# Hand-over from attention to experts in a one-layer language-model tower: added rows fetched in one batch, statistics and roundings one item earlier, shared expert's first block behind the gate products

## Chip, cores and metric

One NeuronCore of one Trainium2 chip runs the whole kernel. The metric is the device time in microseconds (us) of one execution; the median of three timed runs stands below. Each engine works through its own list of instructions in order and meets the others only at semaphores: TensorE (PE; its weight loads are the row PEld), VectorE (DVE), ScalarE (ACT), GpSimd (POOL) and SyncE (SP), which here only issues DMAs.

## The reference

```python
h = take(W.T, x)                       # x: (16, 256) ids; h: (16, 256, 256)
h = h + attn(layernorm(h))             # 6 layers of linear attention, on a_0 = layernorm(h)
#   each layer: n = layernorm(a)*gamma + beta;  q, k, v = split(n @ w_qkv)
#   q = softmax over tokens, k = softmax over channels
#   out = q . (k v^T) @ w_out + b_out;  a = a + out
h = h + ffn(layernorm(h))
#   gate = x @ gate_w (8 experts), top 2 of 8, softmax over the two
#   out = sum over chosen experts of w_e * swiglu_e(x)  +  swiglu_shared(x)
```

There are 4096 tokens (32 tiles of 128), width 256 and a hidden width of 512 in each expert.

## The kernel before

**Stages.** First the embedding table is transposed and the rows of the tokens are gathered into `X` (32 tiles, in SBUF). The normalised `X` then goes through attention; the raw rows h0 wait in DRAM (`h0_rows`) and are added afterwards. Attention is 96 items (6 layers of 16 sequences, 2 tiles each), which all engines take in turn by `item_loop`. Every product is done as three float16 products (high·high, high·low, low·high). On PE, turn t does, in this order: `m` of item t (L723; k-v context), `q` and `k` of item t+2, `p` of item t (L741; needs both halves of `MT`, whose low half DVE writes at L1178), `v` of t+2, and `o` of t (L755 and L759). In the last two turns there is no item t+2, so PE has only m, p and o. Two SP transposes per item, `turn_h` and `turn_eq` (L417, L426), bring `hT` and `eqT`.

**The last turns.** POOL runs ahead of the others: it prepares item t+5 in turn t, so its last turn with work is t = 90. It then goes on to `add_h0(g)` (L605): one DMA that adds 512 KB of h0 to four tiles of `X`. There are eight such groups g of four tiles (two items). Each of them passes:

- `add_h0(g)` on POOL, which needs the last layer's items of these tiles;
- `stats_of(g)` on DVE (L1142), which waits for that DMA (L1144); it is put behind a turn by the table `behind`;
- `root(g)` on POOL (L611), `high(g)` on ACT (L952; normalise and round), `low(g)` on POOL (L624);
- `turn_x(g)` on SP (L467): four transposes into `xT`, a ring of three;
- `gates_of(g)` on PE (L762), `choose(g)` on DVE (L1228; top two, mask and weights), `ranks(g)` on PE (L776), `rank(g)` on DVE (L1258; slot numbers), `scatter_x(g)` on POOL (L629; eight indirect DMAs of token rows to the slots of the chosen experts).

Before the change DVE does `stats_of(0)` behind turn 91 up to `stats_of(4)` behind turn 95; ACT does `high(0)` behind turn 92 and `high(1)` behind turn 94.

**The shared expert.** It is done for blocks i of 256 tokens, two to a group: `up_shared(i, half)` (24 matmuls, L831), then on ACT `silu` (L1038), on DVE the product (L1311), on ACT its rounding (L1042), on DVE the rest (L1317), and `down(i)` on PE (L814), which DVE adds to `X` (L1323). Before the change the first block's two halves stand inside PE's turn 95, before and behind `p`. The eight groups are unrolled; the order of calls is written by hand on each engine. Then `tables()` turns the counts into a list of 39 pairs of expert and block, which a loop works through.

Of the kernel before, what the change touches and what calls it, by code (L numbers as in the profile page):

```python
# [14 lines left out]
P = 128  # L15


def tower(nc, x_ids, tok_w, w_qkv, w_out, b_out, gamma, beta, gate_w, ew1, ew2, ew3, sw1, sw2, sw3, out):
    f32, f16, i32 = mybir.dt.float32, mybir.dt.float16, mybir.dt.int32
    ALU = mybir.AluOpType  # L20
# [58 lines left out]
    with ctx:  # L79
        def sb(name, shape, dt, where=ctx):  # L80
            return where.enter_context(nc.sbuf_tensor(name, shape, dt))

        def sem(name):
            return ctx.enter_context(nc.semaphore(name))
# [136 lines left out]
        gap, gexp, gden, prob0 = (sb(n, [P, GT], f32, ffn) for n in ("gap", "gexp", "gden", "prob0"))  # L221
        hot = sb("hot", [P, 2, TOPK, GT, E], f32, ffn)
        spread = sb("spread", [P, TOPK, GT, E], f32, ffn)
# [41 lines left out]
        s_scat = [sem(f"s_scat{i}") for i in range(ROWS)]  # L265
        s_gw, s_gwhi, s_gwlo, s_gate = (sem(n) for n in ("s_gw", "s_gwhi", "s_gwlo", "s_gate"))
        s_padt, s_pad, s_mask, s_rank, s_slot, s_count, s_table, s_texp, s_outinit = (
# [249 lines left out]
        def _(pool):  # L517
# [111 lines left out]
            def scatter_x(g):  # L629

                pool.wait_ge(s_slot, g + 1)
                for t in range(GT):
                    pool.wait_ge(s_h12, max(1, 4 * g - 2) + t)
                    for c in range(TOPK):
                        pool.indirect_dma_start(out=slot_x, in_=xrow[g % ROWS][:, t, :], in_offset=None,
                                                out_offset=bass.IndirectOffsetOnAxis(ap=sloti[:, g % ROWS, c, t:t + 1], axis=0))\
                            .then_inc(s_scat[g % ROWS], 16)

            add_h0(0)
            add_h0(1)  # L640
            root(0)
            add_h0(2)
            root(1)
            low(0)
            add_h0(3)
            root(2)
            add_h0(4)
            root(3)
            low(1)
            add_h0(5)  # L650
            root(4)
            low(2)
            add_h0(6)
            add_h0(7)
            root(5)
            low(3)
# [23 lines left out]
        def _(pe):  # L680
# [36 lines left out]
            def one(t, p, prep):  # L717
                u = t + 2
                if have(t):
# [3 lines left out]
                    product(m_ps, KH, lambda a, k, o: eqT[p][:, a, o, k, :], lambda b, k: khl[:, b, k, :], s_m)  # L723
                if isinstance(t, int) and t == ITEMS - 1:
                    pe.wait_ge(s_xT[0], 16 * GT)
                    for freed in (s_eqlo, s_vlo):
                        pe.wait_ge(freed, ITEMS)
                    up_shared(0, 0)
                if have(u):
# [7 lines left out]
                if have(t):  # L737
# [3 lines left out]
                    product(p_ps, KH, lambda a, k, o: MT[:, a, k, blk(o)], lambda b, k: wview(Wc, b, 3, k, 0, D), s_p)  # L741
                if isinstance(t, int) and t == ITEMS - 1:
                    up_shared(0, 1)
                if have(u):
# [3 lines left out]
                if have(t):  # L748
# [11 lines left out]
                    last.then_inc(s_o, 1)  # L760

            def gates_of(g):  # L762

                pe.wait_ge(s_xT[g % RING], 16 * GT * (g // RING + 1))
                if g == 1:
                    pe.wait_ge(s_x, NB + ITEMS)
                if g >= 2:
                    pe.wait_ge(s_slot, g - 1)
                for t in range(GT):
                    for i, (a, b) in enumerate(PARTS):  # L770
                        for k in range(KH):
                            last = mm(pb[6 + g % 2][:, t * E:(t + 1) * E], xT[g % RING][:, t, a, k, :],  # L772
                                      gwp[:, b, k, :], start=(i == 0 and k == 0), stop=(i == 2 and k == 1))
                last.then_inc(s_gate, 1)
# [59 lines left out]

            item_loop(pe, one, 2)
            pe.wait_ge(s_gwlo, 1)
            for freed in (s_eqlo, s_klo, s_vlo, s_mlo, s_plo):
                pe.wait_ge(freed, ITEMS)
            gates_of(0)
            gates_of(1)  # L840
            up_shared(1, 0)
            ranks(0)
            up_shared(1, 1)
            down(0, 0, E)
            ranks(1)
# [60 lines left out]
        def _(act):  # L906
# [122 lines left out]

            item_loop(act, one, 2, prepare=True, behind={ITEMS - 4: lambda: high(0), ITEMS - 2: lambda: high(1)})  # L1030

# [12 lines left out]
            def share_exp(g):  # L1044

                act.wait_ge(s_gap, g + 1)
                A(gexp[:, :], gap[:, :], ACT.Exp).then_inc(s_gexp, 1)

            gate(0, 0, 0)
            high(2)  # L1050
            share_exp(0)
            gate(0, 0, 1)
            share_exp(1)
            high(3)
            gate(1, 1, 0)
# [21 lines left out]
        def _(dve):  # L1077
# [137 lines left out]

            item_loop(dve, one, AHEAD, behind={ITEMS - 5 + g: partial(stats_of, g) for g in range(5)})
            add(ITEMS - 1)
# [10 lines left out]
            def choose(g):  # L1228
# [3 lines left out]
                dve.wait_ge(s_gate, g + 1)  # L1232
                link(V.tensor_copy(gates[:, :, :], pb[6 + g % 2][:, 0:GT * E].rearrange("p (t e) -> p t e", t=GT)))
                for t in range(GT):
                    last = V.max(top8[:, t, :], gates[:, t, :])
# [11 lines left out]
                for c in range(TOPK):  # L1247
                    last = V.tensor_tensor(hot[:, g % 2, c, :, :], idxf[:, :, c:c + 1].broadcast_to(shape),
                                           iota8f[:, 0:E].unsqueeze(1).broadcast_to(shape), ALU.is_equal)
                link(last)  # L1250
                V.tensor_tensor(mask[:, g % 2, :, :], hot[:, g % 2, 0, :, :], hot[:, g % 2, 1, :, :], ALU.add).then_inc(s_mask, 1)
                dve.wait_ge(s_gexp, g + 1)
# [5 lines left out]
            def rank(g):  # L1258

                dve.wait_ge(s_rank, g + 1)  # L1260
                bank = pb[6 + g % 2]
                V.tensor_tensor(place[:, :, :], bank[:, GT * E:2 * GT * E].rearrange("p (t e) -> p t e", t=GT),
                                carry[:, g % 2, :].unsqueeze(1).broadcast_to([P, GT, E]), ALU.add)
                link(V.tensor_tensor(carry[:, 1 - g % 2, :], carry[:, g % 2, :], bank[:, 2 * GT * E:2 * GT * E + E], ALU.add))
                link(V.tensor_tensor(spread[:, :, :, :], hot[:, g % 2, :, :, :],
                                     place[:, :, :].unsqueeze(1).broadcast_to([P, TOPK, GT, E]), ALU.mult))
                link(V.tensor_reduce(slotf[:, :, :], spread[:, :, :, :], AX.X, ALU.add))
                V.tensor_copy(sloti[:, g % ROWS, :, :], slotf[:, :, :]).then_inc(s_slot, 1)
# [56 lines left out]
            def gate(i, half):  # L1325
                gated(i, half)
                glow(i, i % 2, half)

            gate(0, 0)
            choose(0)  # L1330
            gate(0, 1)
            stats_of(5)
            choose(1)
            rank(0)
            gate(1, 0)
            share(0, 0)
            gate(1, 1)
            rank(1)
            stats_of(6)
            stats_of(7)  # L1340
# [61 lines left out]
```

## Time and profile before

| | |
|---|---|
| median of three runs | 1520.19 us (1518.33 to 1520.98) |
| the profiled execution, its own time | 1518.33 us |
| its span, first to last instruction | 1516.6 us |
| granted TensorE clock, mean over the span | 0.939 |
| PE busy | 1283.1 us, 85% |
| DVE busy | 1028.5 us, 68% |
| ACT busy | 831.7 us, 55% |
| POOL busy | 971.9 us, 64% |
| embedding stage, attention, shared expert, chosen experts | to about 160, 1006, 1169 and 1516.6 us |

The busy shares are means over stages with different limits. The change lies between 956 us, when DVE ends turn 90, and 1169 us, when the first chosen expert's block starts. Within it, the timeline of one engine shows at each gap what ended it, in square brackets. A granted clock of 1.00 is 2.4 GHz and 0.50 is 1.2 GHz; values between are means over a stretch with both.

### The profile page before, as it was taken

The numbers are of one execution on the slowest core, as the hardware profiler recorded it, in microseconds if no ns is written. First come the engines' busy times: TensorE is split into PE (matmuls) and PEld (weight loads), VectorE is DVE, ScalarE is ACT, GpSimd is POOL, SyncE is SP. The second block draws the span as 40 slices with busy tenths as digits, with TensorE's granted clock in tenths as the row PEclk, the third lists the DMA queues.
The fourth block names the chain that finished last, engine by engine and source line by source line (L and its number), as shares of the span: only waits on it lengthen the run. The fifth ranks groups of instructions, "written<-read, shape, count | busy, mean of one in ns | idle before, by whom it ended". The sixth has DMA issues, their size and how long they took to land. (4 is left out here: it accounts for less than half of the span.)

```text
span 1516.6 us, 37800 instructions
## 1 busy us (share of the span) xinstructions
PE 1283.1 (85%) x11400; PEld 1096.8 (72%) x11401; DVE 1028.5 (68%) x2634; ACT 831.7 (55%) x2253; POOL 971.9 (64%) x967
## 2 busy tenths in 40 slices
PE   2620069999999999999999999877898999999996
PEld 2520058888888888888888888766787888888885
DVE  3235558888888888888888888765456444444443
ACT  2233148777877777787787777665442222222231
POOL 0037589888988988988888888647542333333333
PEclk8755589999999999999999999999999999999998
DMA  9998433253235235333523423684434343434340
GB/s 321 398 323 299 129 69 63 62 128 69 62 69 128 62 64 127 69 62 76 121 59 66 97 61 64 92 113 126 113 99 134 64 65 53 69 54 69 51 69 8
DMA packets 356716, 160.28 MB, mean 106 GB/s; under 512 B 283953, under 2 KB 340273, under 8 KB 356657
## 3 DMA queue, kind: packets, MB, share of 16 engines
q1 hardware_dynamic: 321810, 119.56, 33.7%
q0 software_dynamic: 20064, 25.32, 9.0%
q10 hardware_dynamic: 14784, 14.68, 2.7%
q8 instruction: 29, 0.48, 0.1%
q14 instruction: 29, 0.24, 0.0%
HBM read 46.08 MB, written 44.21 MB: 60 GB/s over the span
## 5 line engine op out<-in xcount | busy, mean ns | idle before, releaser
L712 PE MATMUL bank<-hT,Wc 128*128 128x256 f16 x2304 | 286.3, 275 | 110.5 <-DMA hT<-hhl 104.9
L712 PEld LDWEIGHTS bank<-hT,Wc 128*128 128x128 f16 x2304 | 226.8, 99 | 138.9 <-issue 111.3
L674 POOL DMA_INDIRECT out_rows<-h0b,payin x78 | 121.7, 1560 | 232.6 <-DVE h0b L1370 203.8
L809 PE MATMUL bank<-xTg,W12h 128*128 128x256 f16 x1248 | 187.2, 273 | 0.0
L579 POOL TENSOR_TENSOR h0b<-h0b,rows 128x512 f32<-128x512 f32 x96 | 122.0, 1270 | 94.0 <-issue 47.3
L1038 ACT ACTIVATE silu<-bank 128x512 f32<-128x512 f32 x110 | 65.5, 596 | 211.0 <-PE bank L809 205.2
L1311 DVE SCALAR_TENSOR_TENSOR gT<-bank,silu 128x512 f32<-128x512 f32 x110 | 76.0, 691 | 144.4 <-ACT silu L1038 142.0
L712 PE MATMUL bank<-Wc,MT 128*128 128x256 f16 x1152 | 142.3, 274 | 8.6 <-DVE MT L1178 8.6
L825 PE MATMUL bank<-W3h,gThl 128*128 (+1 forms) x880 | 127.5, 276 | 23.5 <-DVE gThl L1317 20.5
L712 PE MATMUL bank<-khl,eqT 128*128 128x256 f16 x1152 | 141.4, 272 | 5.7 <-issue 0.2
L712 PE MATMUL bank<-Wc,hT 128*128 128x256 f16 x1152 | 141.7, 273 | 0.0
L809 PEld LDWEIGHTS bank<-xTg,W12h 128*128 x1248 | 122.1, 98 | 14.2
L712 PEld LDWEIGHTS bank<-khl,eqT 128*128 128x128 f16 x1152 | 109.7, 98 | 28.9 <-issue 16.5
L1317 DVE TENSOR_TENSOR gThl<-gT,gThl 128x512 f16<-128x512 f32 x110 | 76.6, 696 | 78.1 <-ACT gThl L1042 73.1
L712 PEld LDWEIGHTS bank<-Wc,MT 128*128 128x128 f16 x1152 | 112.6, 98 | 23.1 <-DVE MT L1178 9.7
L1042 ACT ACTIVATE gThl<-gT 128x512 f16<-128x512 f32 x110 | 69.3, 630 | 98.2 <-DVE gT L1311 94.4
L1156 DVE TENSOR_SCALAR h0b<-X,amv,arstd 128x256 f32 (+1 forms) x192 | 79.1, 453 | 64.8 <-POOL arstd L596 64.8
L712 PEld LDWEIGHTS bank<-Wc,hT 128*128 128x128 f16 x1152 | 112.9, 98 | 13.3
L585 POOL TENSOR_TENSOR hhl<-h0b,rows 128x512 f16<-128x512 f32 x96 | 122.1, 1272 | 0.0
L586 POOL TENSOR_TENSOR h0b<-h0b,rows 128x512 f32<-128x512 f32 x96 | 122.0, 1270 | 0.0
L580 POOL TENSOR_TENSOR X<-X,rows (+2 forms) x96 | 121.9, 1270 | 0.0
L825 PEld LDWEIGHTS bank<-W3h,gThl 128*128 128x128 f16 x880 | 85.1, 98 | 49.2 <-issue 31.1
(153 smaller groups left out, 2941.3 us busy)
## 6 DMA issues: line engine op xcount, KB each, us to landing
VW<-in_L_tok_W SPq DMA_DIRECT2D x28, 512.0 KB, 6.3
FST<-in_L_ffn_ew SPq DMA_DIRECT2D x24, 512.0 KB
emb_rows<-h0b ACTq DMA_DIRECT2D x14, 512.0 KB, 8.2
emb_rows<-VR ACTq DMA_DIRECT2D x14, 512.0 KB, 9.4
Wc<-Wn SPq DMA_DIRECT2D x48, 128.0 KB, 2.2
Wst<-in_L_attn_w_qkv SPq DMA_DIRECT2D x6, 768.0 KB, 4.8
h_rows<-X SPq DMA_DIRECT2D x4, 1024.0 KB, 4.5
X<-h_rows POOLq DMA_DIRECT2D x8, 512.0 KB, 6.9
```

The lines of the kernel that those rows point to most:

```text
L579: pool.tensor_tensor(xn[:, :, :], xn[:, :, :], row(0), ALU.mult).then_inc(s_hg, 1)
L580: pool.tensor_tensor(tiles(u), tiles(u), row(2), ALU.add).then_inc(s_xb, 1)
L585: pool.tensor_tensor(h_hi, xn[:, :, :], row(1), ALU.add)
L586: pool.tensor_tensor(hf[:, :, :], xn[:, :, :], row(1), ALU.add).then_inc(s_hf, 1)
L674: pool.indirect_dma_start(out=out_rows, out_offset=bass.IndirectOffsetOnAxis(ap=got(j % PAYS, w, 0, i32), axis=0), in_=yout[j % 2][:, w, : ...
L712: last = mm(to, lhs(a, k, o), moving, start=(i == 0 and k == 0), stop=(i == 2 and k == 1))
L809: last = mm(to, cols((W12h, W12l)[a], e, k, w * HID + (2 * half + c) * P, P), moving, start=(n_ == 0), stop=(n_ == 5))
L825: last = mm(pb[4 + p][:, w * D:(w + 1) * D], gThl[:, p, a, c, w * P:(w + 1) * P], cols((W3h, W3l)[b], e, c, 0, D), start=(n_ == 0), stop=( ...
L1042: A(gThl[:, p, 0, 2 * half:2 * half + 2, :], gT32[:, half, :, :], ACT.Copy).then_inc(s_ghi, 1)
L1156: last = V.tensor_scalar(xn[:, k, :], X[:, bass.ds(seq(w) * TB + k, 1), :].rearrange("p a n -> p (a n)"), amv[p][:, k, 0:1], arstd[p][:, k ...
L1311: V.scalar_tensor_tensor(gT32[:, half, :, :], pb[2 * half + 1][:, :].rearrange("p (c n) -> p c n", c=2), 1.0 / WS, silu[:, half, :, :], AL ...
L1317: V.tensor_tensor(gThl[:, p, 1, c, :], gT32[:, half, :, :], gThl[:, p, 0, c, :], ALU.subtract).then_inc(s_glo, 1)
```

## The change

It does these things:

1. POOL issues `add_h0(0)` to `add_h0(4)` in one go before `root(0)`; `add_h0(5)` goes ahead of `root(3)`; 6 goes ahead of `root(5)` and 7 behind it.
2. DVE does `stats_of(0)` to `stats_of(5)` behind turns 90 to 95, each one turn earlier than before (5 was behind `gate(0, 1)`); `stats_of(6)` is now the first thing behind the last `add(95)`; 7 stays ahead of group 1.
3. ACT does `high(1)` behind turn 93 and `high(2)` behind turn 94; `high(3)` and `share_exp(0)` come ahead of the first `gate`.
4. PE no longer has the shared expert's first block inside turn 95; it comes behind `gates_of(1)`, with `ranks(0)` between its halves.
5. DVE does `choose(0)` ahead of `gate(0, 0)` and `rank(0)` ahead of `choose(1)`; so `hot` needs one copy.
6. `gates_of(g)` for g of 2 or more waits until `choose(g-2)` has copied its gates (`s_gcp`) and not until `rank(g-2)` is done (`s_slot`).
7. `scatter_x` has its loops the other way round and no longer waits for `s_h12`, the count of `up` halves done.

```diff
-        hot = sb("hot", [P, 2, TOPK, GT, E], f32, ffn)
+        hot = sb("hot", [P, TOPK, GT, E], f32, ffn)
...
                 pool.wait_ge(s_slot, g + 1)
-                for t in range(GT):
-                    pool.wait_ge(s_h12, max(1, 4 * g - 2) + t)
-                    for c in range(TOPK):
+                for c in range(TOPK):
+                    for t in range(GT):
...
-            add_h0(0)
-            add_h0(1)
+            for g in range(5):
+                add_h0(g)
             root(0)
-            add_h0(2)
             root(1)
             low(0)
-            add_h0(3)
             root(2)
-            add_h0(4)
-            root(3)
             low(1)
             add_h0(5)
+            root(3)
+            low(2)
             root(4)
-            low(2)
             add_h0(6)
+            root(5)
             add_h0(7)
-            root(5)
             low(3)
             scatter_x(0)
...
-                if isinstance(t, int) and t == ITEMS - 1:
-                    pe.wait_ge(s_xT[0], 16 * GT)
-                    for freed in (s_eqlo, s_vlo):
-                        pe.wait_ge(freed, ITEMS)
-                    up_shared(0, 0)
...
-                if isinstance(t, int) and t == ITEMS - 1:
-                    up_shared(0, 1)
...
                 if g >= 2:
-                    pe.wait_ge(s_slot, g - 1)
+                    pe.wait_ge(s_gcp, g - 1)
...
             gates_of(0)
             gates_of(1)
+            up_shared(0, 0)
+            ranks(0)
+            up_shared(0, 1)
             up_shared(1, 0)
-            ranks(0)
+            down(0, 0, E)
             up_shared(1, 1)
-            down(0, 0, E)
             ranks(1)
             gates_of(2)
...
-            item_loop(act, one, 2, prepare=True, behind={ITEMS - 4: lambda: high(0), ITEMS - 2: lambda: high(1)})
+            item_loop(act, one, 2, prepare=True, behind={ITEMS - 4: lambda: high(0), ITEMS - 3: lambda: high(1), ITEMS - 2: lambda: high(2)})
...
+            high(3)
+            share_exp(0)
             gate(0, 0, 0)
-            high(2)
-            share_exp(0)
             gate(0, 0, 1)
             share_exp(1)
-            high(3)
             gate(1, 1, 0)
...
-            item_loop(dve, one, AHEAD, behind={ITEMS - 5 + g: partial(stats_of, g) for g in range(5)})
+            item_loop(dve, one, AHEAD, behind={ITEMS - 6 + g: partial(stats_of, g) for g in range(6)})
             add(ITEMS - 1)
...
                 link(V.tensor_copy(gates[:, :, :], pb[6 + g % 2][:, 0:GT * E].rearrange("p (t e) -> p t e", t=GT)))
+                dve.sem_inc(s_gcp, 1)
...
+            stats_of(6)
+            choose(0)
             gate(0, 0)
-            choose(0)
+            rank(0)
             gate(0, 1)
-            stats_of(5)
             choose(1)
-            rank(0)
             gate(1, 0)
             share(0, 0)
             gate(1, 1)
             rank(1)
-            stats_of(6)
             stats_of(7)
```

## Rows read from the trace of the kernel before

**Rows 1.** The page, part 1: busy time, share of the span, instructions of each engine.

```profile
PE 1283.1 (85%) x11400; PEld 1096.8 (72%) x11401; DVE 1028.5 (68%) x2634; ACT 831.7 (55%) x2253; POOL 971.9 (64%) x967
```

**Rows 2.** Timeline of PE, turn 91 to the third gate product: start, duration, instruction.

```profile
956.32 1.47 PE L712 MATMUL bank<-khl,eqT 128*128 128x256 f16 x12
...
964.18 1.47 PE L712 MATMUL bank<-khl,eqT 128*128 128x256 f16 x12
...
971.78 2.31 PE L712 MATMUL bank<-Wc,MT 128*128 128x256 f16 x12 [3.51 <-DVE MT L1178]
...
977.39 1.47 PE L712 MATMUL bank<-khl,eqT 128*128 128x256 f16 x12
...
982.56 1.48 PE L712 MATMUL bank<-Wc,MT 128*128 128x256 f16 x12 [1.07 <-DVE MT L1178]
...
990.79 1.48 PE L712 MATMUL bank<-Wc,MT 128*128 128x256 f16 x12 [2.26 <-DVE MT L1178]
...
998.19 0.61 PE L809 MATMUL bank<-xT,W12h 128*128 128x256 f16 x4 [2.36 <-DMA xT<-xrow]
...
1005.63 0.60 PE L759 MATMUL bank<-PR,vT 128*128 128x256 f16 x4
...
1010.28 0.80 PE L772 MATMUL bank<-gwp,xT 128*128 128x8 f16 x24 [3.47 <-DMA xT<-xrow]
...
1026.63 0.78 PE L772 MATMUL bank<-gwp,xT 128*128 128x8 f16 x24 [4.38 <-DMA xT<-xrow]
```

**Rows 3.** Timeline of DVE, from the end of turn 90 to group 1.

```profile
955.66 0.67 DVE L1207 TENSOR_TENSOR EQhl<-bank,EQhl 128x512 f16<-128x512 f32 x1
...
967.89 1.40 DVE L1147 BATCH_NORM_STATS2 stats<-X 128x6 f32<-128x256 f32 x4 [3.82 <-DMA X<-h_rows]
...
1006.27 0.69 DVE L1163 SCALAR_TENSOR_TENSOR X<-bank,X 128x512 f32<-128x512 f32 x1 [0.89 <-PE bank L759]
...
1008.86 0.18 DVE L1233 COPY gates<-bank 128x32 f32<-128x32 f32 x1
...
1010.92 0.19 DVE L1251 TENSOR_TENSOR mask<-hot 128x32 f16<-128x32 f32 x1
...
1028.43 0.69 DVE L1317 TENSOR_TENSOR gThl<-gT,gThl 128x512 f16<-128x512 f32 x1 [0.70 <-issue]
...
1036.67 0.17 DVE L1243 CAST xrow<-idx 128x4 f32<-128x4 uint32 x1 [1.99 <-remote]
...
1038.15 0.69 DVE L1311 SCALAR_TENSOR_TENSOR gT<-bank,silu 128x512 f32<-128x512 f32 x1
```

**Rows 4.** Timeline of POOL: the first two added groups.

```profile
961.37 2.81 POOL L609 DMA_DIRECT2D X<-h_rows  x2
```

**Rows 5.** Tiles X (950 to 1040 us) and eqT (880 to 1000): issue to landing.

```profile
DMA to landing us min/median/max: 6.5/6.9/11.3
...
DMA to landing us min/median/max: 2.8/2.8/8.9
```

**Rows 6.** Timeline of ACT: `high(0)`, its normalising and its rounding.

```profile
977.23 2.06 ACT L961 ACTIVATE h0b<-X,nmr,rstd 128x256 f32<-128x256 f32 x4
979.32 1.06 ACT L976 ACTIVATE xrow<-h0b 128x1024 f16<-128x1024 f32 x1
```

**Rows 7.** Stretches: length, busy PE, PEld, DVE, ACT, POOL, clock, DMA, GB/s.

```profile
1010.30:1016.00 5.70, 5.70 (x48) 4.22 (x49) 2.63 (x11) 4.88 (x6) 4.64 (x3) 0.50 0.18 31
...
1026.60:1030.50 3.90, 3.87 (x41) 2.97 (x42) 3.10 (x10) 1.91 (x2) 2.99 (x4) 0.56 0.80 200
1030.50:1051.80 21.30, 17.17 (x146) 13.39 (x144) 11.15 (x52) 8.09 (x13) 17.15 (x20) 0.92 0.31 108
```

**Rows 8.** The chain that ended last: one `up` half at full clock.

```profile
1158.13 2.63 PE bank L809 x24
```

**Rows 9.** The page, part 5: the first of the four steps behind an `up` half.

```profile
L1038 ACT ACTIVATE silu<-bank 128x512 f32<-128x512 f32 x110 | 65.5, 596 | 211.0 <-PE bank L809 205.2
```

**Rows 10.** POOL's waits from 1000 to 1170 us: total, times, longest.

```profile
POOL slot_x L635 <- PE bank L809: 8.3, 7, 1.8
```

More of the change, by code:

```diff
@@ L265, in tower @@
         s_scat = [sem(f"s_scat{i}") for i in range(ROWS)]
-        s_gw, s_gwhi, s_gwlo, s_gate = (sem(n) for n in ("s_gw", "s_gwhi", "s_gwlo", "s_gate"))
+        s_gw, s_gwhi, s_gwlo, s_gate, s_gcp = (sem(n) for n in ("s_gw", "s_gwhi", "s_gwlo", "s_gate", "s_gcp"))
         s_padt, s_pad, s_mask, s_rank, s_slot, s_count, s_table, s_texp, s_outinit = (
@@ L760, in one @@
                     last.then_inc(s_o, 1)
+            item_loop(pe, one, 2)
+            pe.wait_ge(s_gwlo, 1)
+            for freed in (s_eqlo, s_klo, s_vlo, s_mlo, s_plo):
+                pe.wait_ge(freed, ITEMS)
             def gates_of(g):
@@ L833, in up_shared @@
                 up(i, half, E, lambda b, k: xT[g % RING][:, t0:t0 + 2, b, k, :])
[L835 to L838, printed above, removed]
             gates_of(0)
             gates_of(1)
+            up_shared(0, 0)
+            ranks(0)
+            up_shared(0, 1)
             up_shared(1, 0)
-            ranks(0)
+            down(0, 0, E)
             up_shared(1, 1)
-            down(0, 0, E)
             ranks(1)
@@ L1247, in choose @@
                 for c in range(TOPK):
-                    last = V.tensor_tensor(hot[:, g % 2, c, :, :], idxf[:, :, c:c + 1].broadcast_to(shape),
+                    last = V.tensor_tensor(hot[:, c, :, :], idxf[:, :, c:c + 1].broadcast_to(shape),
                                            iota8f[:, 0:E].unsqueeze(1).broadcast_to(shape), ALU.is_equal)
                 link(last)
-                V.tensor_tensor(mask[:, g % 2, :, :], hot[:, g % 2, 0, :, :], hot[:, g % 2, 1, :, :], ALU.add).then_inc(s_mask, 1)
+                V.tensor_tensor(mask[:, g % 2, :, :], hot[:, 0, :, :], hot[:, 1, :, :], ALU.add).then_inc(s_mask, 1)
                 dve.wait_ge(s_gexp, g + 1)
@@ L1264, in rank @@
                 link(V.tensor_tensor(carry[:, 1 - g % 2, :], carry[:, g % 2, :], bank[:, 2 * GT * E:2 * GT * E + E], ALU.add))
-                link(V.tensor_tensor(spread[:, :, :, :], hot[:, g % 2, :, :, :],
+                link(V.tensor_tensor(spread[:, :, :, :], hot[:, :, :, :],
                                      place[:, :, :].unsqueeze(1).broadcast_to([P, TOPK, GT, E]), ALU.mult))
```

## The prediction

> **What bounds the kernel now.** I read the page first. PE is the busiest engine at 85% [rows 1], and what it does in all is the same before and after, so only its gaps and its clock can change. The timelines of PE, DVE, POOL and ACT around the hand-over (950 to 1050 us) come next, because every moved call lies there. The reader should look at the brackets on PE: in turns 92 to 94 it waits for DVE's low half of `MT` (3.51, 1.07, 2.26 us), then for transposed tiles (2.36, 3.47, 4.38 us) [rows 2]. The first of these is not DVE's work: DVE itself sat 3.82 us in `stats_of(0)`, until the first added rows had landed [rows 3]. POOL could not issue them before 961.37, since its last attention turn ends there [rows 4]. The table of stretches shows the second price of a gap: PE stands still from 1006.8 to 1010.28 (3.47 us) and then runs at half clock, 0.50, to 1016; after 4.38 us idle it has 0.56 to 1030.5 [rows 2, 7]. After 2.36 us idle its matmuls kept their full-clock duration.
>
> **Statistics one turn earlier (parts 1 and 2).** POOL's last turn works on item 95, whose input DVE gives in turn 90 ahead of the new call; so POOL still ends at 961.37, and `add_h0(0)` is issued then, as before. It landed 6.5 us later, at 967.9. DVE, however, is now in front of `stats_of(0)` at 956.3, the end of turn 90 [rows 3], and stands there 11.6 us and not 3.8: +7.8 us. Behind it on DVE lies the whole of turn 91: the addition of item 90, the low halves of `vT` and `MT`. PE can do m(91), q(93) and k(93), to about 960.3, and then has to wait for `MT` until 971.7, 11.4 us in place of none, and comes out of it at half clock. In the kernel before, 971.78 was p(92); now it is p(91). The next m before was at 977.39 for item 93; now it is m(92). What is late by a whole item recovers a part, because before, m(92) to m(93) took 13.2 us with the stall in it, and m(91) to m(92) 7.9 without one [rows 2]: m(93) now comes at about 977.4 + 8.3 = 985.7, 0.4 us being allowed for late transposes. That is +8.3.
>
> The five additions are issued 1.4 us apart [rows 4] from 961.4 on. An `eqT` landed in 2.8 us alone and in 8.9 beside two additions [rows 5], so an addition occupies the DMA engines for about 3 us (estimate: 6.1 over two), and the five for 15, from 964 to 979. `hT(95)` and `eqT(93)` are issued at about 976 and 978 into the end of that. I take 4 to 5, since only the fifth addition is left by then: ACT's next EQhl is then not held up by more than a microsecond. The bounds are 0 and +6. The Trainium skill (DMA: Bandwidth & Descriptors, Queues, rings and completion order) has each engine take turns between its queue rows, a packet at a time; by that rule a transpose shares with an addition and does not stand behind all five, which keeps this term near its lower end. The 8.9 us beside two additions show that sharing can still cost 6. The same page (Rules for kernel authors) advises to issue a transfer early and wait for it late; the change issues groups 2 to 4 earlier, and moves the wait for group 0 earlier too, and it is the second that lies on the chain.
>
> **`high(1)` and `high(2)` one slot earlier (part 3).** One `high` takes ACT 2.06 + 1.06 = 3.1 us [rows 6]. Behind turn 93 it now stands ahead of `vT` and of `MT`(94). In the kernel before nothing was there; p(94) started at 990.79, 8.2 us behind p(93). With 3.1 us of ACT ahead, of which about 1 is hidden by DVE's `stats_of(3)` and its addition, p(94) comes 2 us later still: about +10.3, at 1001.1. PE waits 3.8 us for it, and behind a gap of 3.47 the clock was at half [rows 2, 7]; that may add 1 to 2 us. `high(2)` behind turn 94 takes the place of `high(1)`: nothing.
>
> **PE's filler taken out (part 4).** In turn 95 the first `up` half waited for the transposes until 998.19 and stood ahead of p(95); o(95) ended at 1006.1 [rows 2]. Without it p(95) starts when `MT` is there: o(94) ends at 1004.6 and m(95) at 1005.9 (1.3 us to a product of 12, 1.9 to an o), ACT comes out of `high(2)` at 1006.2, both halves of `MT` take 1.6 us more, p(95) runs to 1009.2, the rounding on ACT 0.6, and o(95) ends at about 1011: +5 and not +10. What has been left out, two halves at 2.63 us [rows 8], has to be paid behind it.
>
> **The head of the shared expert (parts 2, 3, 5).** `gates_of(0)` follows at once; `gates_of(1)` waits for DVE's add(95), ahead of which `stats_of(5)` stands, until 1013. Then comes the new order's worst point. DVE's next call is `stats_of(6)`. `add_h0(6)` stands on POOL behind `root(4)`, that behind `low(2)`, that behind ACT's `high(2)`, which ends at about 1006.2. So it is issued at about 1010 and lands 7 us later, at 1017 (11.3 at worst) [rows 5]. DVE passes it at 1018.8; the mask of `choose(0)` takes 2.1 us from the first copy [rows 3], so `ranks(0)` can start at 1021. The copy of gates is 9.9 us later than the 1008.86 before. PE does the first `up` half from 1013.9 to 1016.6 and then stands for more than 4 us and gets the half clock: the second half takes 5.2 in place of 2.6, to 1026. `up`(1, 0), `down`(0) and `up`(1, 1) follow to 1033.5; the third gate product comes at 1034 against 1026.63: +7.2. Its transposes are long there, so the wait of 4.38 us for them and the 3.47 before it are gone; these 7.9 us, and the half clock behind each (about 2.8 and 1.7 us), are what the change gives back, and they are in these figures.
>
> **What group 1 gives back.** Before, DVE came out of the last rest of block 1 at 1029.1 and reached the product of block 2 only at 1038.15 [rows 3]: rank(1), `stats_of(6)`, `stats_of(7)`, `choose(2)`, and a stall of 1.99 us by something remote that held PE, ACT and DVE alike until 1036.67. After: `up`(1, 1) ends at 1033.5, the four steps behind it (0.60 us on ACT [rows 9], 0.69 on DVE [rows 3], and two like them) end at 1036.2, and one `stats_of` less and no remote stall leave 5.5 us: 1041.7, which is +3.5; with the stall, +5.5. From there both kernels have the same order on every engine, and I let the shift stay to the end. Half of the remote stall: +4.5; half a microsecond for the half clock at p(94) that the later waits do not hide: +5.
>
> **The rest (parts 6, 7).** The wait on `s_slot` did not end last at the third gate product, which waited for its transposes [rows 2]. In the later groups `s_gcp` is passed earlier than `s_slot`, and both long before PE asks. The wait on `s_h12` held POOL 8.3 us in seven pieces [rows 10]. In groups 3 to 5 POOL next waits for ACT's rounding in any case; in the last group its rows land some 2.7 us earlier, which is ahead of the first chosen block in either case. Both are taken at 0; bounds 0 and, for denser scatters that get in the way of other transfers, +8 (below). ACT has two table loads fewer, both beside waits: 0.
>
> **Sum.** Taken along the chain, as shift against the kernel before: `stats_of(0)` and the turn behind it +8.3; `high(1)` +2.0, so p(94) is at +10.3; the filler out of turn 95 -5.3, so o(95) is at +5.0; the wait for `add_h0(6)` +4.9, so the first copy of gates is at +9.9; from there to the third gate product 15.2 us in place of 17.8, -2.6 (two halves more, but no wait for transposes), so it is at +7.3; group 1 -3.8, so the product of block 2 is at +3.5; half the remote stall +1; clock at p(94) +0.5. That is +5.0. On the profiled execution that is 1518.33 + 5 = 1523.3; it was the fastest of three, 1.9 us under the median, and the predicted median is 1520.19 + 5 = 1525.2.
>
> **Rivals.**
>
> *Slack takes it all (20%).* The groups behind 1030 have their own waits; in the stretch 1030.5 to 1051.8 PE was busy only 17.17 of 21.3 us [rows 7]. If group 1 recovers all 7 and not 3.5, the time is 1520 to 1522. For it: 4.1 us of idle there. Against it: DVE and ACT, in order, carry that stretch, and they are the ones that are late.
>
> *Crowded DMAs (12%).* The five additions hold `eqT(93)` to the 8.9 us seen, and `add_h0(6)`, issued beside twelve transposes, takes 11.3 us in place of 7: +4 and +4 make 1533, or 1530 if slack takes 3 of them. For it: the rows of X and eqT; against it: the additions are nearly done when `eqT(93)` is issued.
>
> *Denser scatters (11%).* The pacing by `s_h12` kept scatters from running ahead of PE; without it scatters bunch up, and if PE's idle 4.1 us of the stretch from 1030.5 on, in which two groups were scattered back to back, come from that, a third of them may come in each of the five later groups, 1.4 each: 1525 + 7 = 1532. Against it: the pacing ended last only seven times [rows 10] in front of 64 DMAs.
>
> *The gaps it removes are worth more (12%), the other side.* If `add_h0(6)` lands by about 1012 (o(95) by 1006.5, ACT's `high(2)` by 1001), DVE passes `stats_of(6)` at 1014, PE has no gap as long as the 3.47 us before, keeps the full clock, and the third gate product comes at 1027, no later than before. Group 1 then gives back 3.5 and the remote stall another 2: -3 to -6, 1516. It decides at the end of `stats_of(6)`: before about 1015 the change gains. Against it: DVE's 11.6 us at `stats_of(0)` are sure, and they alone use up 8.
>
> **How the numbers follow.** The forecast holds 45%. A measurement of this kernel can tell about 0.2%, 3 us, from no change. The forecast's case and the two crowded ones are slower: 0.68; slack: 0.20 the same; the last 0.12 faster. The range reaches from the slack case's lower edge, 1518.5, to the crowded cases, 1533; the forecast's own range is 1523 to 1528.
>
> **What would show it.** DVE's `stats_of(0)` starts at 967.9 after a wait of 11 to 12 us; PE has a gap of about 11 us at p(91), another over 3 at p(94); o(95) ends at 1009 to 1013; DVE's wait in front of `stats_of(6)` is 3 to 5 us; no wait of PE for `xT` at the third gate product, which comes at 1032 to 1037; product of block 2 at 1041 to 1044. I am wrong if `add_h0(0)` lands before 963, if the third gate product comes before 1028, or if the shift there is not the shift at the end.

## The result and the profile after

The changed kernel takes 1548.67 us (median of four runs, 1547.54 to 1548.8) against 1520.59 for the kernel before, timed beside it; the ratio is 1.0176, 95% interval 1.0162 to 1.0191. By the ratio that is 27 us slower, where 5 had been forecast, and it lies outside the range given. The sign was right and the size was not. The profiled execution of the changed kernel is its slowest, 1553.85 us, and that of the kernel before is its fastest, so the two traces differ by 35.5 us in span and not by 27; the medians and ratios carry the amounts, the traces the places.

The work is the same. The number of PE instructions has not changed; busy PE rises from 1283.1 to 1293.1 us as the mean granted clock falls from 0.939 to 0.931 (compare [rows 1]):

```profile
PE 1293.1 (83%) x11400; PEld 1098.9 (71%) x11401; DVE 1027.6 (66%) x2634; ACT 829.2 (53%) x2251; POOL 971.6 (63%) x967
```

**The hand-over.** First the places of which the forecast speaks. Timeline of PE in the changed kernel (answers to [rows 2]):

```profile
972.70 2.74 PE L708 MATMUL bank<-Wc,MT 128*128 128x256 f16 x12 [11.39 <-DVE MT L1171]
...
978.70 1.47 PE L708 MATMUL bank<-khl,eqT 128*128 128x256 f16 x12
...
991.68 1.48 PE L708 MATMUL bank<-Wc,MT 128*128 128x256 f16 x12 [1.03 <-DVE MT L1171]
...
1001.35 2.74 PE L708 MATMUL bank<-Wc,MT 128*128 128x256 f16 x12 [3.69 <-DVE MT L1171]
...
1012.62 0.60 PE L748 MATMUL bank<-PR,vT 128*128 128x256 f16 x4
...
1014.78 0.74 PE L768 MATMUL bank<-gwp,xT 128*128 128x8 f16 x24 [0.97 <-DVE X L1156]
...
1024.22 0.19 PE L780 MATMUL bank<-mask,before 128*128 128x8 f16 x1 [6.06 <-DVE mask L1245]
...
1040.28 0.74 PE L768 MATMUL bank<-gwp,xT 128*128 128x8 f16 x24
```

Timeline of DVE in the changed kernel (answers to [rows 3]):

```profile
968.81 1.41 DVE L1140 BATCH_NORM_STATS2 stats<-X 128x6 f32<-128x256 f32 x4 [11.59 <-DMA X<-h_rows]
...
1013.98 0.66 DVE L1156 SCALAR_TENSOR_TENSOR X<-bank,X 128x512 f32<-128x512 f32 x1
...
1020.10 1.40 DVE L1140 BATCH_NORM_STATS2 stats<-X 128x6 f32<-128x256 f32 x4 [5.47 <-DMA X<-h_rows]
...
1021.84 0.16 DVE L1226 COPY gates<-bank 128x32 f32<-128x32 f32 x1
```

POOL's five additions, and the landing of all of them from 950 to 1040 us (to [rows 4, 5]):

```profile
962.25 6.73 POOL L609 DMA_DIRECT2D X<-h_rows  x5
```

```profile
DMA to landing us min/median/max: 6.5/8.2/14.9
```

The whole trace is 0.9 us late at the end of turn 90 already (POOL's first addition is at 962.25 and not 961.37). With that allowed for, the forecast schedule holds to within about 1.5 us through p(91), p(93), p(94) and o(95). The reader should see in the first row of PE the 11.39 us of standing still, and in the fourth the 3.69 us in front of p(94) and the half clock that follows (12 matmuls in 2.74 us and not 1.48, at a granted clock of 0.50). The first larger miss is `add_h0(6)`: DVE waits 5.47 us for it and not 3 to 5, so `ranks(0)` is 3 us later than forecast, and the third gate product comes at 1040.28 and not 1034. The size of that wait belongs to this execution: with the same hand-over DVE waited 2.42 us there in experiment 2 below and 1.68 in experiment 6.

**The groups behind it.** From the third to the eighth gate product PE has the same order of calls in both kernels, and the forecast let the shift stay. It doubled: 13.65 us at the third, 26.6 at the eighth (1157.91 against 1131.36), and 37.0 at the first chosen expert's block (1205.82 against 1168.81). From there to the end both take 346 to 348 us. The two stretches, kernel before and changed kernel (columns as in [rows 7]):

```profile
1026.63:1131.36 104.73, 90.85 (x910) 76.88 (x911) 56.12 (x217) 49.34 (x74) 62.56 (x62) 0.95 0.41 114
```

```profile
1040.28:1157.91 117.63, 96.75 (x916) 78.72 (x913) 53.91 (x209) 49.89 (x75) 54.37 (x52) 0.90 0.36 93
```

For the same number of PE instructions, five groups take 23.5 us each in place of 20.9, at a mean clock of 0.90 in place of 0.95. What happens in them is seen in one piece of the timeline of all engines, changed kernel, at the end of the fourth group's scatters, which begin at 1084.01:

```profile
1088.14 0.75 PE L768 MATMUL bank<-gwp,xT 128*128 128x8 f16 x24
...
1091.43 0.49 PE L805 MATMUL bank<-xT,W12h 128*128 128x256 f16 x3 [0.55 <-issue]
...
1092.87 0.27 PE L805 MATMUL bank<-xT,W12h 128*128 128x256 f16 x1 [0.95 <-issue]
...
1093.48 0.96 POOL L634 DMA_INDIRECT slot_x<-xrow,sloti  x1 [0.30 <-issue]
1093.58 0.27 PE L821 MATMUL bank<-W3h,gThl 128*128 128x256 f16 x1 [0.23 <-issue]
1094.30 0.49 PE L821 MATMUL bank<-W3h,gThl 128*128 128x256 f16 x3 [0.45 <-issue]
1095.71 0.60 PE L821 MATMUL bank<-W3l,gThl 128*128 128x256 f16 x4 [0.91 <-issue]
1095.75 0.19 DVE L1226 COPY gates<-bank 128x32 f32<-128x32 f32 x1 [4.67 <-remote]
```

PE, which has its operands, drops to one to four matmuls in each 0.7 us; the brackets say "issue", which means that it waited for nothing that the profile shows. DVE stands 4.67 us, from 1091.08 on, in front of a copy whose source PE had finished at 1088.89. Both go on 1.3 us after POOL has issued the last of the eight scatters. PE has such gaps in each of the eight bursts (0.5 us in the last, 2.2 to 5.2 in the others), and goes on 1.2 to 1.8 us behind the last scatter. Added up, PE's waits (engine, line, released by: total, times, longest) in the stretch of the shared expert, kernel before and changed kernel:

```profile
PE bank L809 <- issue: 7.7, 9, 1.1
...
PE bank L825 <- issue: 2.9, 4, 1.1
```

```profile
PE bank L805 <- issue: 14.1, 20, 1.9
PE bank L821 <- issue: 4.6, 7, 1.1
```

and DVE's in front of the copy of gates, likewise:

```profile
DVE gates L1233 <- remote: 4.5, 3, 1.8
```

```profile
DVE gates L1226 <- remote: 18.0, 5, 5.0
```

Not all of this is new: the kernel before had its "remote" waits partly in front of other calls. In front of all calls they add up to 10.9 us before and 20.8 after.

### The profile page after: what moved, and what is told of

Its sections match the earlier page's. It is cut to its first block and busy times, and to the rows that moved or that the text cites. A ratio compares the mean times of both kernels' runs of the same rounds, so it can differ in the third digit from the quotient of the medians.

```text
span 1552.1 us, 37797 instructions
## 1 busy us (share of the span) xinstructions
PE 1293.1 (83%) x11400; PEld 1098.9 (71%) x11401; DVE 1027.6 (66%) x2634; ACT 829.2 (53%) x2251; POOL 971.6 (63%) x967
## 5 line engine op out<-in xcount | busy, mean ns | idle before, releaser
L821 PE MATMUL bank<-W3h,gThl 128*128 (+1 forms) x880 | 132.2, 283 | 25.9 <-DVE gThl L1311 22.5
L708 PEld LDWEIGHTS bank<-khl,eqT 128*128 128x128 f16 x1152 | 109.6, 98 | 28.9 <-issue 16.3
```

Of the source, the lines that this page charges most:

```text
L708: last = mm(to, lhs(a, k, o), moving, start=(i == 0 and k == 0), stop=(i == 2 and k == 1))
L821: last = mm(pb[4 + p][:, w * D:(w + 1) * D], gThl[:, p, a, c, w * P:(w + 1) * P], cols((W3h, W3l)[b], e, c, 0, D), start=(n_ == 0), stop=( ...
```

## The experiments

The two theories at the start were *bunching* (eight scatters in one go hold the other engines up at the end of each burst) and *hand-over* (the whole 27 us come from the later start of the shared expert). Each ratio is to the kernel before, timed beside the kernel in question; its median moved from 1520.6 to 1525.5 us between groups of experiments, so kernels of different groups are compared by their ratios.

**1 to 4: the parts apart.** Edits, in this order: the scatter edit alone on the kernel before; the scatter edit undone on the changed kernel; the wait alone taken out; the order alone turned round with the waits kept where they were in the row of eight.

```diff
 # 1, on the kernel before            (2 is the reverse, on the changed kernel)
-                for t in range(GT):
-                    pool.wait_ge(s_h12, max(1, 4 * g - 2) + t)
-                    for c in range(TOPK):
+                for c in range(TOPK):
+                    for t in range(GT):
 # 3, on the kernel before
-                    pool.wait_ge(s_h12, max(1, 4 * g - 2) + t)
 # 4, on the kernel before
-                for t in range(GT):
-                    pool.wait_ge(s_h12, max(1, 4 * g - 2) + t)
-                    for c in range(TOPK):
+                for c in range(TOPK):
+                    for t in range(GT):
+                        if t % 2 == 0:
+                            pool.wait_ge(s_h12, max(1, 4 * g - 2) + 2 * c + t // 2)
```

> The kernel before with part 7 alone: the scatters' loops turned round and the wait on s_h12 taken out; the hand-over is the old one. Theory bunching (eight scatters issued without a break hold up PE and DVE for some 4 us at the end of each burst, and the pause of 1 to 2 us that s_h12 put behind the sixth avoided that): gates 3 to 7 get short PE gaps of 0.4 to 1.2 us within 7 to 12 us after each burst begins, and the time is 12 to 20 us over the kernel before, 1532 to 1541. Rival hand-over (all of the change's 28 us comes from the later start of the shared expert and from what is then out of step): within 3 us of the kernel before, 1518 to 1523.

> The changed kernel with part 7 undone: loops and wait on s_h12 as before, the new hand-over kept. Theory bunching: the groups behind 1060 us have 18 to 20 us each again, and the time is 1530 to 1536, 8 to 14 us over the kernel before (the third gate product stays 13 us late). Rival hand-over: it stays at 1546 to 1550.

> The kernel before with the wait on s_h12 taken out and the old order of loops (both scatters of a tile in a row). Theory bunching: as slow as part 7 whole, 12 to 20 us over the kernel before. Rival order (it is the order of the loops that costs, since the two scatters of one tile no longer follow each other): within 3 us of the kernel before.

> The kernel before with the new order of loops, and the waits on s_h12 kept at the same places in the row of eight (ahead of the first, third, fifth and seventh, with the same values). Theory bunching: within 3 us of the kernel before. Rival order: 12 to 20 us over it.

| | median us, before 1523.51 | ratio | 95% interval |
|---|---|---|---|
| 1, scatter edit alone | 1541.80 | 1.0107 | 1.0086 to 1.0128 |
| 2, hand-over alone | 1529.65 | 1.0033 | 1.0019 to 1.0047 |
| 3, wait taken out alone | 1544.02 | 1.0128 | 1.0108 to 1.0147 |
| 4, order of loops alone | 1523.23 | 0.9992 | 0.9980 to 1.0004 |

Hand-over as the whole cause falls: alone it costs 0.33%, 5.0 us. The four waits on `s_h12` are worth 16 to 20 us, the order of the loops nothing. The two parts add up to 1.40% or 1.61%, the change is 1.76%: most of it. The 2 to 5 us that are left may be what they do to each other, but the three intervals together are about as wide. In experiment 2 the third gate product came at 1033.91 and the eighth at 1138.78, +7.3 and +7.4 against the kernel before: with the waits back, the shift does not double. In experiment 3 the same five groups take 24.2 us each with the old hand-over:

```profile
1026.80:1147.67 120.87, 100.45 (x911) 79.60 (x911) 56.67 (x218) 50.03 (x76) 63.36 (x63) 0.89 0.38 100
```

**When the gap begins.** The windows below reach from the first scatter of a burst to the first gap of PE behind it, all at a granted clock of 1.00. Changed kernel, four of its windows; then experiment 3:

```profile
1028.16:1037.12 8.96, 8.70 (x77) 7.17 (x74) 5.44 (x28) 5.23 (x7) 6.98 (x7) 1.00 0.26 91
1044.02:1049.42 5.40, 5.26 (x55) 4.53 (x53) 4.44 (x33) 2.09 (x3) 4.18 (x5) 1.00 0.47 125
1084.01:1090.88 6.87, 6.86 (x82) 6.07 (x80) 2.89 (x5) 2.36 (x4) 5.35 (x6) 1.00 0.34 98
...
1153.77:1160.75 6.98, 6.98 (x83) 6.08 (x80) 2.99 (x5) 2.46 (x4) 5.46 (x6) 1.00 0.21 76
```

```profile
1075.91:1082.79 6.88, 6.88 (x82) 6.07 (x80) 2.92 (x5) 2.38 (x4) 5.35 (x6) 1.00 0.34 98
```

In six of the eight bursts of the changed kernel PE gets through 151 to 163 instructions (matmuls and weight loads) and then starves, whether that takes 6.3 us or 9.0. In the second burst, which begins 5.8 us behind the first, it is 108 after 5.4 us. The first gap of PE in the eighth is a wait for DVE and tells nothing. The six made a third theory, *supply*: while scatters are issued without a break, PE gets no new instructions and lives on the 160 or so that it holds.

**5, 6, 8: a break behind the fourth scatter.** 5 is on the kernel before, 6 on the changed kernel, and in both POOL waits until the first four scatters have landed; 8 is on the kernel before with a break that waits for nothing.

```diff
 # 5 and 6, in place of the waits on s_h12 (6 also goes back to the old order of loops)
+                    if t == 2:
+                        pool.wait_ge(s_scat[g % ROWS], 16 * (TOPK * GT * (g // ROWS) + 4))
 # 8, in place of the waits on s_h12; spare is a tile of 128x256
+                    if t == 2:
+                        for n_ in range(4):
+                            pool.memset(spare[:, :], 0.0).then_inc(s_spare, 1)
+                            pool.wait_ge(s_spare, 4 * g + n_ + 1)
```

> The kernel before with another pause: instead of the four waits on s_h12, POOL waits ahead of the fifth scatter of each group until the first four have landed. Theory supply (while scatters run without a break PE gets no new instructions and stops when the 160 or so that it holds are used up, 7 us into the burst at full speed; any break in the middle fills it up again): no gap of PE in any of the eight bursts, and 4 to 10 us under the kernel before, whose break behind the sixth still leaves 1.4 us in each of two groups and 2 to 4 us in the first three. Rival pacing by PE (it is the tie to PE's own progress that helps, not the break): slower than the kernel before by more than 3 us.

> The changed kernel with the same break behind the fourth scatter, tile by tile in the old order of loops. Theory supply: the 18 to 20 us of the scatters vanish and a few more; what stays is the hand-over, about 5 us over the previous run of this call, 1519 to 1526. Rival (the later start of the shared expert brings its own gaps): 1530 or more.

> The kernel before without the waits on s_h12, and with four small fills on POOL ahead of the fifth scatter of each group: a break of 1 to 2 us that waits for nothing. Theory supply: a break of any kind helps, the time is within 4 us of the run with the wait for landing. Rival landing (the scatters in flight have to be done before others get through): PE's gaps stay and the time is over 1535.

5 takes 1513.78 us, ratio 0.9948 (0.9933 to 0.9962): 8 us under the kernel before. 6 takes 1519.58, ratio 0.9985 (0.9973 to 0.9996): the changed hand-over with a break is no slower than the kernel before, and 0.37%, 5.6 us, over 5. 8 takes 1514.01, ratio 0.9951 (0.9929 to 0.9973). POOL's break in 5 was 2.13 us at the fourth group; the four fills of 8 took 1.4:

```profile
1079.53 0.95 POOL L636 DMA_INDIRECT slot_x<-xrow,sloti  x1 [2.13 <-DMA slot_x<-xrow,sloti]
```

In 8 PE has no "issue" gap left; its waits from 1025 to 1150 us are these alone:

```profile
PE bank L830 <- DVE gThl L1322: 10.3, 5, 3.2
PE bank L777 <- DMA xT<-xrow: 5.1, 1, 5.1
PE bank L814 <- DVE gT L1316: 3.2, 1, 3.2
```

and the five groups take 19.8 us each (columns as in [rows 7]):

```profile
1026.65:1125.78 99.13, 88.72 (x910) 76.77 (x911) 59.57 (x218) 49.11 (x74) 70.96 (x86) 0.95 0.43 121
```

So it is neither PE's own progress nor the landing of the scatters that a break needs: 1.4 us in which POOL issues none will do. 5 still had one gap (1.26 us, fourth group), and 6 had nine short ones, 4.4 us in all, so there are not none as expected, but the times came out as the supply theory had them.

**7: the traffic of the scatters taken away.** On experiment 3. This kernel leaves out part of the computation: 256 of the 260 elements of each scattered row are not written, and the chosen experts work on rows of zeros.

```diff
-    pool.indirect_dma_start(out=slot_x, in_=xrow[g % ROWS][:, t, :], in_offset=None,
+    pool.indirect_dma_start(out=slot_x, in_=xrow[g % ROWS][:, t, D:ROW], in_offset=None, element_offset=D,
...
-                                       slot_x[bass.ds(at, W2), 0:D].bitcast(f16)).then_inc(s_xg[j % 2], 16)
+                                       slot_x[E * CAP:E * CAP + W2, 0:D].bitcast(f16)).then_inc(s_xg[j % 2], 16)
```

> As the kernel with the wait taken out and the old order of loops, but each scatter writes only the last 4 of the 260 elements of a row (16 bytes for 1040; the same number of scatters, rows and slots), and the chosen experts' blocks read rows of zeros, so that part of the computation is left out. Theory bytes (the gaps come from the traffic of 133 KB in each scatter): the gaps go away and the time falls to 1520 to 1526. Rival descriptors (they come from the number of rows or from their issue on POOL): the gaps stay, 1538 to 1546.

It takes 1541.14 us, ratio 1.0122 (1.0107 to 1.0136), like experiment 3. POOL's queue over one burst, experiment 3 (1074 to 1089 us) and experiment 7 (1075 to 1090): packets, MB, share of the 16 DMA engines:

```profile
q0 software_dynamic: 384, 1.07, 29.3%
```

```profile
q0 software_dynamic: 256, 0.02, 2.0%
```

A fiftieth of the bytes and the same gaps (PE's "issue" waits add up to 16.3 us in 7 and 17.2 in 3). Traffic is not the cause. What is left is the issue of indirect DMAs on POOL, or the number of their rows; these two were not parted. But the count of instructions is not fixed here: the first gap came after 157 to 174 in the fourth to sixth burst and after 194 in the seventh:

```profile
1145.09:1154.09 9.00, 8.95 (x98) 7.41 (x96) 4.10 (x17) 3.36 (x6) 7.17 (x7) 1.00 0.02 1
```

**11, 12: where the break stands.** On the kernel before, the fills of experiment 8 ahead of the third, fifth and seventh scatter (11), and ahead of the third alone (12).

```diff
 # 11, on the kernel of experiment 8
-                    if t == 2:
+                    if t:
...
-                            pool.wait_ge(s_spare, 4 * g + n_ + 1)
+                            pool.wait_ge(s_spare, 4 * (3 * g + t - 1) + n_ + 1)
 # 12, likewise
-                    if t == 2:
+                    if t == 1:
```

> The kernel before with the four small fills (1.4 us) ahead of the third, fifth and seventh scatter of each group, in place of the waits on s_h12. Theory supply: one break behind the fourth already leaves no gap, so the time is that of the single break within 3 us, 1511 to 1517; if it is lower, the slower pace of scatters gives something else back. Rival: more breaks make the last scatters late and the first chosen block waits, over 1520.

> The kernel before with the same break of four small fills ahead of the third scatter alone, so that six follow without a break. Theory supply: PE holds some 160 instructions, 7 us at full speed, and six scatters last 6 times 1.27 and about 2 us behind the last, 9 us in all, so PE has a gap of about 1 to 2 us late in each burst, beginning 7 us behind the break: 1516 to 1524. Rival (any break in a group is as good as another): 1511 to 1516 and no gap.

11 takes 1518.04 us beside 1525.47, ratio 0.9947 (0.9928 to 0.9965): the same as one break behind the fourth. 12 takes 1529.25, ratio 1.0032 (1.0016 to 1.0047): slower than the kernel before, and 12 us over experiment 8, with gaps that add up to 1.6 to 3.6 us in each of the third to the seventh burst. Not any break will do; that rival falls. But the sum given for supply was too low as well: in the fifth burst the first gap came 4.5 us behind the break and not 7. From burst to gap PE got through 195 instructions here, only 35 more than the 160 without a break:

```profile
1084.50:1093.23 8.73, 8.71 (x99) 7.62 (x96) 4.59 (x22) 4.08 (x6) 7.06 (x10) 1.00 0.43 83
```

In the terms of the supply theory, a break that comes when little has been used up fills little. Whether that is so, or the break was too short, no run tells.

**9, 10: what the hand-over costs.** Both on experiment 6 (ratio 0.9985). 9 gives DVE's statistics their old turns; 10 puts the first block's two `up` halves back into PE's turn 95.

```diff
 # 9
-    behind={ITEMS - 6 + g: partial(stats_of, g) for g in range(6)}
+    behind={ITEMS - 5 + g: partial(stats_of, g) for g in range(5)}
...
+            stats_of(5)
             stats_of(6)
             choose(0)
 # 10
+                if isinstance(t, int) and t == ITEMS - 1:
...
+                    up_shared(0, 0)
...
+                if isinstance(t, int) and t == ITEMS - 1:
+                    up_shared(0, 1)
...
-            up_shared(0, 0)
...
-            up_shared(0, 1)
```

> The changed kernel with the break behind the fourth scatter, and with DVE's statistics back behind turns 91 to 95 (5 and 6 at the head of the shared expert). Theory first wait (the 11.6 us in which DVE stands ahead of turn 91 are what the hand-over costs): DVE waits about 4 us there, and 4 to 7 us of the 6 that separate the two kernels with this break come back, 1512 to 1516. Rival second wait (what counts is when the sixth group's rows land ahead of the first choice of experts): that wait stays and the time is within 2 us of 1519.6.

> The changed kernel with the break behind the fourth scatter, and with the shared expert's first block back in PE's turn 95. Theory: two halves of 2.6 us are again done in gaps, but p(95) waits for the transposes until about 1007 and the head still waits for the sixth group's rows, so the gain is 0 to 3 us: 1517 to 1520. Rival filler (losing the filler is the main price of the hand-over): 1512 to 1515.

9 takes 1523.81 us, ratio 0.9994 (0.9978 to 1.0011): nothing gained, perhaps 1 us lost. 10 takes 1520.92, ratio 0.9973 (0.9958 to 0.9988): 1.8 us under 6 by the ratios, with intervals that overlap. That agrees with the 0 to 3 us expected, and the filler is not the main price of the hand-over. In 9 DVE's first wait shrank as expected, and the second one grew, from 1.68 us in experiment 6 to 5.68:

```profile
968.64 1.41 DVE L1142 BATCH_NORM_STATS2 stats<-X 128x6 f32<-128x256 f32 x4 [3.66 <-DMA X<-h_rows]
...
1024.12 1.40 DVE L1142 BATCH_NORM_STATS2 stats<-X 128x6 f32<-128x256 f32 x4 [5.68 <-DMA X<-h_rows]
```

The waits from 974 to 990 us in experiment 9 show where the 8 us went:

```profile
ACT EQhl L1005 <- DMA eqT<-EQhl: 8.4, 1, 8.4
...
PE bank L746 <- ACT PR L1010: 7.4, 1, 7.4
```

and so does the landing of the transposes `eqT`, in the view of that tile:

```profile
DMA to landing us min/median/max: 2.8/2.9/16.2
```

With turn 91 no longer held back, `eqT(93)` is issued at 966.58 us, in the middle of the five additions, and takes 16.2 us to land. In the changed kernel it is issued only at 980.23, behind DVE's long wait, and PE did not wait in turn 92. The first-wait theory falls in its form: the price of the hand-over is paid either in front of turn 91 or behind the additions. The Trainium skill (DMA: Bandwidth & Descriptors, Queues, rings and completion order) has a DMA engine take turns between queue rows packet by packet; 16.2 us against 2.8 says that here this does not keep a transpose short beside five additions, and the measurement decides.

## Why the prediction was wrong

**`stats_of(0)` earlier, +8.3.** Right, place and size: wait of DVE 11.59 us (forecast 11.6), of PE 11.39 (11.4). That it could be undone by itself was not claimed, and experiment 9 shows that it could not.

**Additions and transposes.** Right for the changed kernel: PE did not wait in turn 92, and 1.03 us in turn 93. The bound of +6 for crowding was too low for other orders (experiment 9, +13 on one transpose).

**`high(1)`, +2, and half clock at p(94).** Right: 3.69 us of gap (3.8), and 12 matmuls in 2.74 us behind it.

**Filler out, o(95) at +5, third gate product at +7.3.** In experiment 2, where a wait on `s_h12` broke the first burst, the third gate product was at +7.3. That the figures are equal is in part luck: POOL's first addition was at 959.76 there, 1.6 us earlier than in the kernel before, so 8.9 us had built up since. In the changed kernel it was +13.65, 6.3 over the forecast. Half of that was there at `ranks(0)` (1024.22 and not 1021): 0.9 from the earlier shift, the rest mostly because `add_h0(6)` was issued at 1011.99 and not at 1010 and landed 8 us later. The other half came behind it, with the first burst of scatters, now unbroken (a wait of 2.85 us of DVE and 2.2 us of PE's gaps).

**Group 1 gives back 3.8, net +5.** The hand-over's net comes out right: 0.33%, 5.0 us, in experiment 2, and 5.6 between experiments 5 and 6. In the trace of experiment 2 group 1 gave back its part (the product of block 2 at 1042.07 against 1038.15, +3.9), but the shift did not stay there as the forecast had it: it was +7.4 at the eighth gate product. So the way to the right net was in part luck.

**The wait on `s_h12`, at 0 (bounds 0 and +8). This is the step that failed.** It is worth 16 us (experiment 1) to 20 (experiment 3). The price was taken from how long POOL had waited [rows 10] and from what POOL had to do next. That tells what the wait cost, not what it prevented. The 8.3 us of POOL's waits were the breaks without which PE and DVE stop. The rival "denser scatters" named the mechanism and gave it 11%, but priced it by PE's idle time in one stretch of the kernel before, 1.4 us a group, and left out DVE's stop of up to 5 us and the half clock behind the gaps. What came was 2.6 us a group more than before in the five groups between gate products, and more in the last two. The trace of before had what was needed. In groups 0 to 2 the waits on `s_h12` never held; PE's gaps were 1.8 to 3.8 us a group there, and DVE stopped for 4.45 us in group 2:

```profile
1060.51 0.27 PE L809 MATMUL bank<-xT,W12h 128*128 128x256 f16 x1 [1.11 <-issue]
...
1064.21 0.69 DVE L1323 SCALAR_TENSOR_TENSOR X<-bank,X 128x512 f32<-128x512 f32 x1 [4.45 <-remote]
```

In the later groups, where the waits held, PE's gaps were 1.4 us in two and none in three. The "remote" stall of 1.99 us [rows 3], which was taken for chance and halved, ends 1.6 us behind the last scatter of the first burst.

**`s_gcp`, `hot`, order of the loops, at 0.** The order is shown to be 0 (experiment 4, -0.08%, interval to +0.04%). The other two were not tried alone.

## What to carry to other kernels

A wait is priced by what runs while it holds and what starts when it is gone, not by how long its engine stood in it: look for the places where the same wait did not hold, and see what they look like. Where POOL issues eight indirect DMAs in a row beside a busy PE, try a break in the middle; here one behind the fourth (1.4 us of small fills, or until the first four had landed) made the kernel 0.5% faster than before (ratio 0.9951 or 0.9948). When a wait is taken out of a hand-over, check what it had covered: the 8 us in front of turn 91 came back as a transpose that took 16.2 us beside five additions.

## What was not expected of the hardware

While POOL issued indirect DMAs each 1.27 us without a break, PE ran on, in six of eight bursts for 151 to 163 instructions, then did one to four matmuls per 0.7 us until 1.2 to 1.8 us behind the last of them, and DVE stopped for up to 5.0 us. It did not depend on the bytes (1.07 or 0.02 MB in a burst), nor on the order of the tiles; a break of 1.4 us behind the fourth removed it, one behind the second did not.

PE without instructions fits at first sight: the Trainium skill (Runtime: NRT & Kernel Launch, Instruction fetch mechanics) has each sequencer draw its instructions in ahead of execution over a DMA queue of its own, at a mostly hidden cost. The trace has packets of such queues. In the changed kernel, from 1040.3 to 1157.9 us, one queue brought seven of 16 KB while PE did 1829 instructions, some 260 to a packet, so it is most likely PE's:

```profile
q8 instruction: 7, 0.11, 0.5%
```

These packets were not late. In the burst of 1084.01 one began at 1085.00 and took 0.93 us, the next began at 1100.31, and PE starved between them, from 1090.88 to 1095.71; no such packet landed where it went on. In seven of the eight bursts none was under way while PE starved. (A second queue brought packets of 8 KB, of which one fell within PE's gaps in each of two bursts; whose they are is not known.) So the traces do not bear out that the fetch of instructions over DMA was held up, and the count, 108 to 194 in bursts without a break, is too loose to show a store of fixed size. That PE and DVE lacked instructions was inferred from that count alone; what POOL's issue takes from them stays open.
